# Two gate groups in place of four for the last thirteen tiles, and eight output buffers in place of four in the expert stage

### What is the reference?

```
x = x + conv(_ln_c(x))        # q, k, v spikes (LIF over 4 steps), q (k^T v), LIF, Wp, LIF
t = tokens(x)
t = t + ffn(_ln_t(t))

ffn(x):  gate = softmax(x @ Wg)                     # 8 experts
         topv, topi = top_k(gate, 2);  topv /= sum(topv) + 1e-6
         out = sum over e of (gelu(x @ W1[e] + b1[e]) @ W2[e] + b2[e]) * scores[:, e]
```

### What does the change do?

The cuts 39 and 45 leave, so the groups of tiles 36 to 38 and 39 to 41 become one of six tiles, in slot 17, and those of 42 to 44 and 45 to 48 one of seven, in slot 19. Slots 16 and 18 have no group of their own any more; there are 7 groups instead of 9. Nothing else in the slots' order is written differently: `norm2_slot`, the order of POOL's sends and the counts that others wait for follow from the cuts.

`target`, `rows_out` and `rows_sent` become eight each (`OUTS`), used in turn by piece number; `rows_in` stays at four (`DEEP`). `rows_out` takes 2048 instead of 1024 float32 columns of `osp`.

```
-    GATE_CUTS = [0, 7, 15, 23, 30, 36, 39, 42, 45, TILES]
+    GATE_CUTS = [0, 7, 15, 23, 30, 36, 42, TILES]
...
     DEEP = 4
-    assert PIECES % DEEP == 0
+    OUTS = 8
+    assert PIECES % DEEP == 0 and PIECES % OUTS == 0
...
-        target = [sb(f"target{i}", [128, HALVES], I32) for i in range(DEEP)]
+        target = [sb(f"target{i}", [128, HALVES], I32) for i in range(OUTS)]
...
         rows_out = [osp[:].bitcast(F32)[:, i * ROWS:(i + 1) * ROWS].rearrange("p (a c) -> p a c", a=HALVES)
-                    for i in range(DEEP)]
+                    for i in range(OUTS)]
...
-        rows_sent = [sem(f"rows_sent{i}") for i in range(DEEP)]
+        rows_sent = [sem(f"rows_sent{i}") for i in range(OUTS)]
...
-            for b in range(DEEP):
-                sp.wait_ge(rows_sent[b], 16 * HALVES * (PIECES // DEEP))
+            for b in range(OUTS):
+                sp.wait_ge(rows_sent[b], 16 * HALVES * (PIECES // OUTS))
...
             def send(j):
-                b = j % DEEP
+                b = j % OUTS
...
-            def set_target(j, b, n):
+            def set_target(j, b):
                 v.wait_ge(piece_turned, j + 1)
-                if not (isinstance(n, int) and n == 0):
-                    v.wait_ge(rows_sent[b], 16 * HALVES * n)
-                v.scalar_tensor_tensor(target[b][:], rows_in[b][:, :, C + 1], piece_rank[:, j:j + 1],
+                if j >= OUTS:
+                    v.wait_ge(rows_sent[j % OUTS], 16 * HALVES * (j // OUTS))
+                v.scalar_tensor_tensor(target[j % OUTS][:], rows_in[b][:, :, C + 1], piece_rank[:, j:j + 1],
                                        rows_in[b][:, :, C], ALU.not_equal, ALU.add).then_inc(piece_read, 1)
...
-            def add_b2(j, b):
+            def add_b2(j):
...
-                v.tensor_tensor(rows_out[b], PS[:, down_bank(j), 0:ROWS].rearrange("p (a c) -> p a c", a=HALVES),
+                v.tensor_tensor(rows_out[j % OUTS], PS[:, down_bank(j), 0:ROWS].rearrange("p (a c) -> p a c", a=HALVES),
                                 b2_e.unsqueeze(1).to_broadcast([128, HALVES, C]), ALU.add).then_inc(rows_ready, 1)
```

More of the change, by code:

```diff
@@ L1026, in next_piece @@
                 set_up(j + AHEAD, (j + AHEAD) % DEEP)
-                add_b2(j, j % DEEP)
-                set_target(j + AHEAD, (j + AHEAD) % DEEP, (j + AHEAD) // DEEP)
+                add_b2(j)
+                set_target(j + AHEAD, (j + AHEAD) % DEEP)
             def piece_step(k):
@@ L1038, in piece_step @@
                         rows_down(j, j)
-                        set_target(j, j, 0)
+                        set_target(j, j)
                 else:
```

### Where does the old version spend its time?

How to read it: one execution, slowest core, us unless ns; L and a number is a source line. 1 busy time by engine, 2 the same in 40 slices (tenths; PEclk the granted TensorE clock), 3 DMA queues, 4 the chain that set the end, 5 groups by cost and what they waited for, 6 DMA issues and landing times. The chain is left out here.

```text
span 507.9 us, 9844 instructions
## 1 busy us (share of the span) xinstructions
PE 343.0 (68%) x2634; PEld 287.7 (57%) x2634; DVE 387.2 (76%) x1404; ACT 293.1 (58%) x688; POOL 214.9 (42%) x233
## 2 busy tenths in 40 slices
PE   2666868556575365532587886689999999999100
PEld 2343535334443143322477776689999999999000
DVE  5588797999879989999788873666666666665196
ACT  3467575666564765544486663356666666667083
POOL 3000000047272057461766777545565555556300
PEclk9976565867557777655599999799999999999755
DMA  6911010112121113343422233322222222221399
GB/s 166 295 33 17 17 18 16 18 38 66 29 63 39 17 41 105 89 106 83 106 69 71 79 103 114 96 64 80 75 76 76 65 73 76 63 73 36 116 349 302
DMA packets 62198, 43.37 MB, mean 85 GB/s; under 512 B 29105, under 2 KB 56793, under 8 KB 62144
## 3 DMA queue, kind: packets, MB, share of 16 engines
q1 hardware_dynamic: 53696, 28.85, 21.8%
q0 software_dynamic: 6720, 12.97, 8.4%
q10 hardware_dynamic: 1728, 0.94, 0.6%
HBM read 22.09 MB, written 19.91 MB: 83 GB/s over the span
## 5 line engine op out<-in xcount | busy, mean ns | idle before, releaser
L519 POOL DMA_INDIRECT by_expert<-XG,place x98 | 98.1, 1001 | 184.8 <-DVE place L904 157.1
L504 POOL DMA_INDIRECT by_token<-osp,target x112 | 112.0, 1000 | 75.1 <-issue 74.8
L1386 PE MATMUL PS<-w_now,hid 128*128 128x128 f32 x896 | 109.1, 275 | 0.0
L1386 PEld LDWEIGHTS PS<-w_now,hid 128*128 128x128 f32 x896 | 105.1, 193 | 0.0
L629 ACT ACTIVATE hid<-PS,b1c 128x256 f32<-128x256 f32 x224 | 88.3, 475 | 23.4 <-PE PS L1375 20.1
L1373 PE MATMUL PS<-rows_high,w_high 128*128 128x256 f32 x224 | 69.5, 310 | 11.4 <-DVE rows_low L1005 10.2
L638 ACT ACTIVATE w_now<-W_s 128x512 f32 x56 | 35.4, 632 | 54.2 <-PE PS L1386 53.1
L1374 PE MATMUL PS<-rows_low,w_high 128*128 128x256 f32 x224 | 64.6, 288 | 0.0
L1375 PE MATMUL PS<-rows_high,w_low 128*128 128x256 f32 x224 | 64.5, 288 | 0.0
L1243 PE MATMUL PS<-xT,wT 128*128 128x392 f32 x96 | 61.0, 767 | 0.7 <-ACT xT L574 0.7
L1021 DVE TENSOR_TENSOR osp<-PS,b2b 128x256 f32<-128x256 f32 x56 | 23.7, 424 | 38.5 <-PE PS L1386 38.5
(11 more groups left out here) (178 smaller groups left out, 566.3 us busy)
## 6 DMA issues: line engine op xcount, KB each, us to landing
rows_in<-by_expert SPq DMA_DIRECT2D x56, 130.0 KB, 2.1
X<-in_x SPq DMA_DIRECT2D x7, 448.0 KB, 6.2
out<-X SPq DMA_DIRECT2D x7, 448.0 KB, 6.1
xT<-by_token SPq DMA_DIRECT2D x3, 896.0 KB, 7.5
xT<-in_L_ffn_W SPq DMA_DIRECT2D x4, 512.0 KB
by_token<-osp,target POOLq DMA_INDIRECT x112
H_all<-by_token SPq DMA_DIRECT2D x2, 896.0 KB, 11.5
W_s<-by_token SPq DMA_DIRECT2D x2, 896.0 KB, 11.4
```

The source lines that it names most:

```text
L504: pool.indirect_dma_start(by_token, bass.IndirectOffsetOnAxis(ap=target[b][:, a:a + 1], axis=0), rows_out[b][:, a, :], None, bounds_check= ...
L519: pool.indirect_dma_start(by_expert, bass.IndirectOffsetOnAxis(ap=place[g % SENDING][:, k, r:r + 1], axis=0), XG[g % SENDING][:, r, :], No ...
L1386: m = pe.matmul(PS[:, down_bank(j), a * 128:a * 128 + 128], hid[b % 2][:, hb, a * 128:a * 128 + 128], w2_now[b % 2][:, hb * C:hb * C + C], ...
```

### How long did it take before?

| | us |
|---|---|
| median of 3 runs | 510.55 |
| the runs | 510.22 to 513.09 |
| the profiled execution | 509.81 |
| its span, first to last instruction | 507.9 |
| PE, DVE, ACT, POOL busy | 343.0, 387.2, 293.1, 214.9 |

### What did the forecast say?

It took DVE's gated slots, a hole where `target` waited for `send(9)` in POOL's queue, then PE's rhythm as bounds. With POOL deciding, piece 17 moved from 336.21 to 325.5 us, 10.7 gained: 499.5 us, range 495 to 505.

### Faster or slower?

New time over old: 0.975, so faster.

The changed kernel took 498.98 us (median of 4 runs, 497.66 to 499.74), the kernel before 511.69 us beside it (4 runs, 510.22 to 513.09): a ratio of 0.975, 95% interval 0.972 to 0.978, so 2.5% faster. The profiled execution took 499.74 us (span 497.7), that of before 509.81 (507.9). The lines of the code behind the edit stand one lower now: `target` is L1014, `send` L505.

A forecast was written before the change was run, and what follows sets the result against it.

The forecast's parts named there:

- Eight buffers, 9.85 us: `target` of pieces 12 and 13: waits of 1.96 and 6.96 us go, and 0.93 us for a down product.
- The whole, 10.7 us: `target` of piece 17 moves from 336.21 to 325.5 us, and the whole time falls by as much.
- POOL's path: POOL's queue from slot 18 to the end of `send(9)`: 42 DMAs of 1.311 us, `target` of piece 17 at 325.5 us.
- DVE's path: DVE in slots 16 to 19: fewer group instructions save 4.7 us; `target` of piece 17 at 321.7 us by DVE alone.
- The wait at piece 17, "3.8 us": `target` of piece 17 waits 3.8 us for `send(9)`, as POOL comes later than DVE.
- I take no loss: PE's pause of 2 to 3 us behind piece 17 costs no clock; 1.7 us as the other bound.
- Rival 1: DVE sets the pace all the way, POOL keeps up: 14.5 us gained, 495.7 us; chance 0.14.
- Rival 2: POOL idles three or four us longer in slots 17 and 18: 6 to 8 us gained, 502 to 504; chance 0.12.
- Rival 3: Buffers don't take the wait away, piece 13 still waits for `send(9)`: 6.9 us lost, 517 us; chance 0.03.
- Rival 4: POOL's DMAs slow down: at 1.57 us each all gain is gone, at 1.70 us the time is 516; chance 0.05.

The follow-up runs named there:

- the edit to POOL's alone: `send(9)` put among the scatters of the last group instead of behind them, against the changed kernel: 500.33 us, 0.976 of before.

### Why was the prediction right, point by point?

- **Eight buffers, 9.85 us.** Right: 9.91 by the ruler. The stall went nowhere in that kernel, as worked out: no `target` waits.
- **The whole, 10.7 us.** 11.6 by the ruler (107.21 to 95.61). Beside the buffers' 9.85 the forecast left 0.85 us for the groups; the ruler gives them 1.7 (97.30 to 95.61). In plain times the profiled executions differ by 10.1 us, because slot 16 began 1.85 us later in the later one, and the medians by 12.7. That the time came within 0.6 us of the 499.5 forecast is closer than the terms were.
- **POOL's path.** It decides, as forecast. By the ruler its start was 31.83 us (269.54 - 237.71), where the forecast had 33.19 (269.05 - 235.86); 42 DMAs took 1.3255 us each (1.311), landing and wake-up 1.38 us (1.37), and t17 was 88.88 (89.6). The start is the term that was mis-sized: 2.36 us earlier than before instead of 1.0. Slot 18 began 1.32 us earlier, and in it the last place came 1.10 us after the first spike (267.96 to 269.06) instead of 2.18 (267.43 to 269.61), since no group's add and statistics stand there any more. In plain times 269.54 looks right beside 269.05, as the later slot 16 covers this.
- **DVE's path, the step that was mis-sized most.** "On DVE's path together 1.0 + 3.7 = 4.7 us" measured 2.2. By the ruler it would have reached t17 at 88.88 - 0.60 = 88.28 us, where the forecast had 85.8 (321.7 - 235.86) and the later bound 89.5 (325.4 - 235.86). Slots 16 and 17 gained 1.32 us (31.57 to 30.25; 1.0 forecast) and slot 18 gained 2.14 (15.02 to 12.88; 3.7). Slot 19 up to piece 11 lost 0.95 (19.84 to 20.79) where I had put zero, and from piece 11 to 17 another 0.29 was lost (24.07 to 24.36 without waits). The loss in slot 19 is of the size of the wider add (1.09 us for 0.69) and of three more statistics at 1.46 / 7 = 0.21 us, together 1.03. That it is these was not tried. In slot 18 the added narrow instructions showed the fault: I priced instructions at their pitch in a row where they fill gaps. The earlier trace rows are from that very kind of place: there a step with three fillers took 0.64 us before (238.30 to 238.94), and 0.62 without any after (269.26 to 269.88). The other narrow ones left with work that depends on other engines, and how the rest of the 2.14 divides stays open, ACT's part with the tables and the normalisations included. Timeline of DVE before, that step's two ends:

```profile
238.30 0.26 DVE L1129 SCALAR_TENSOR_TENSOR H_all<-VV,osg,H_all 128x49 f32<-128x49 f32 x1
...
238.94 0.27 DVE L1129 SCALAR_TENSOR_TENSOR H_all<-VV,osg,H_all 128x49 f32<-128x49 f32 x1
```

- **The wait at piece 17, "3.8 us".** 0.60: DVE came 2.5 us later than forecast, and POOL 0.7 us earlier. As POOL's path was still the later one, the total was hardly touched by the error on DVE's. That was luck: with 0.6 us more on DVE, DVE would have set t17.
- **"I take no loss" of clock.** Right here, where the pause behind piece 17 was 0.28 us and not the 2 to 3 us forecast. For a pause of that length it would not have held: after 2.10 us, with one load, the clock behind it was 0.57, and from those up products to the next ones 5.07 us went by instead of 3.43 (328.59 to 333.66). That 1.64 us is about the 1.7 us taken as the other bound; a longer pause, the 3.50 us with seven buffers, cost 2.9.
- **Rival 1, DVE sets the pace and POOL keeps up, 495.7.** DVE was as late as POOL, but because it was slow; where DVE was made faster, POOL's wait returned.
- **Rival 2, POOL idles longer.** It did idle longer before sends 0 and 1 (3.60 and 3.03 us, had 1.76 before the first) and before the first place of slot 18 (3.77 for 1.69). All of that is ahead of the start, which by the ruler still came 1.4 us earlier than forecast, so it cost nothing.
- **Rival 3, slower by 6.9 us without the buffers' relief.** The mechanism is real: with four buffers the new cuts lost 1.2%, 6.1 us. The buffers did take the wait away.
- **Rival 4, POOL's pace at 1.57 us and more.** Not seen: 1.3255, with 43.17 us of issuing for 42 DMAs, 1.03 each. The Trainium skill ("SBUF — State Buffer", section "SBUF: two separate sides") has GpSimd locked out of the port pair that it shares with VectorE while a VectorE instruction of certain kinds holds it. With DVE busy for 42.83 of those 55.67 us, 77%, the issues took 1.03 us, and 1.01 in the window of the earlier trace rows (36.53 / 36), where DVE was busy for 68%; no run here shows whether the lock is in that difference.

The two groups are worth 1.7 us on top of the buffers by the ruler, about 0.5% by the ratios, whose intervals touch (0.978 to 0.982 and 0.972 to 0.978); without the buffers they lose 6 us, and with one load for each piece they bring nothing.

### What carries over to other kernels?

When a stall is removed, work out the next latest path on each queue, not only on the engine that stalled: here two paths came out within 0.6 us of each other, and the edit to POOL's alone gained 0.24 us by the ruler. A large group saves its engine instructions and makes others wait for the batch; price the saved instructions by taking them away or adding them where they stand, not by their pitch, and give transfers enough buffers before moving them back in a queue. Before comparing traces to a microsecond, align them at the last point that the kernels have in common.

### What did the runs show that I had not expected?

- Narrow DVE instructions that wait for nothing were nearly free where they filled gaps: 24 of them cost 0.29 us between the spike steps of slot 18, and 0.62 us in slot 19, which has none.
- A register load on DVE held its queue: some 0.5 us stood ahead of an instruction that uses it (0.56 us at the split of W1, 0.48 us at the add when two loads stood together), and with one load for each piece, ahead of the add, neither showed. Where the load stands counts, then, and not only how many there are; one load left ahead of the split was not tried.
- PE's pauses ahead of products: after 1.07 us in the changed kernel (1.65 before) the first product took 0.39 us, at the high level; after 2.10 us the clock was 0.57 from 330 to 334 us, after 3.50 us it was 0.50 from 330 to 333 us, where 0.50 of full speed is the lower level, 1.2 GHz. The changed kernel's timeline of PE, the pauses of 1.07 us and 0.28 us:

```profile
321.94 0.39 PE L1374 MATMUL PS<-rows_high,w_high 128*128 128x256 f32 x1 [1.07 <-DVE rows_low L1006]
...
329.35 0.39 PE L1374 MATMUL PS<-rows_high,w_high 128*128 128x256 f32 x1 [0.28 <-DVE rows_low L1006]
```

- Executions with the same code ahead began slot 16 up to 3.4 us apart. The cause stays open.
